# First attention layer with all its products in single-pass parts, query tiles in pairs, and the output product inside the loop

## What was changed

The attention of the first layer is written anew, without a hardware loop. Scores, values, all projections and the output are made of three products of single-pass parts (high with high, high with rest, rest with high). So ScalarE rounds each operand to its high part and VectorE subtracts to get the rest: for q, k, v, transposed probabilities and attention outputs, from PSUM; GpSimd makes the rests of the weights. Query tiles are taken two at a time in the values (256 columns) and the output. The probabilities aren't normalized; ScalarE multiplies the output product of a head by the inverted sum as it keeps it, and GpSimd adds it to x. The gate is multiplied into the output weights, and the biases of v and the output are gathered in one row before the loop, with 16 float32 products. Projections come last in a step, output products ahead of the values; both use bank 7. The weights of v come for two heads at once, those of the output at the very start. The last row sums, norm statistics and scales are placed into the last steps.

The core of the diff, without the removed lines (they are in the code above), the declarations of semaphores, GpSimd's part and the tail:

```diff
 ...
+            sp.dma_start(core.arena[:, 0:16 * D], A["l0_wo"].rearrange("p h d -> p (h d)")).then_inc(core.wo_in, 16)
 ...
+    DUOS = STEPS // 2
+    PER = TILES // 2
     SCALE = float(np.float32(HD) ** np.float32(-0.5))
+    PASSES = ((0, 0), (0, 1), (1, 0))
 ...
+    PLAN = {0: (0, "k1"), 1: (0, "q1"), 2: (0, "v1"), 3: (1, "k0"), 4: (1, "q0"), 5: (0, "v2"), 6: (0, "v3"),
+            8: (1, "k1"), 9: (1, "q1"), 10: (2, "k0"), 11: (2, "q0"), 14: (2, "v0")}
+    groups = [(0, "k0"), (0, "q0"), (0, "v0")]
+    group_at = {}
+    w_uses = [(-1, "group", 0), (-1, "group", 2)]
+    for u in range(STEPS + 3):
+        if u >= 4 and u % 2 == 0:
+            w_uses.append((u, "out", (u - 4) // 2))
+        if u < STEPS and u % 16 in PLAN:
+            b, what = PLAN[u % 16]
+            if u // 16 * 2 + b < HEADS:
+                group_at[u] = len(groups)
+                w_uses.append((u, "group", len(groups)))
+                groups.append((u // 16 * 2 + b, what))
 ...
+        probs = ht[:]
+        kept_out = core.sgn[:].rearrange("p (t d) -> p t d", t=2)
+        h_part = [core.sb(f"h_part{m}", [P, KT, TOKENS], F32R, ctx) for m in range(2)]
+        qk_part = [[core.sb(f"qk_part{b}{m}", [P, 2, KT, HD], F32R, ctx) for m in range(2)] for b in range(2)]
+        wv_part = [core.sb(f"wv_part{m}", [P, KT, 2 * HD], F32R, ctx) for m in range(2)]
+        wo_part = [[core.sb(f"wo_part{b}{m}", [P, D], F32R, ctx) for m in range(2)] for b in range(2)]
+        q = [[core.sb(f"q{b}{m}", [P, TOKENS], F32R, ctx) for m in range(2)] for b in range(2)]
+        k = [[core.sb(f"k{b}{m}", [P, TOKENS], F32R, ctx) for m in range(2)] for b in range(2)]
+        v = [[core.sb(f"v{b}{m}", [P, TILES, HD], F32R, ctx) for m in range(2)] for b in range(3)]
+        pt = [[core.sb(f"pt{b}{m}", [P, TILES, 2 * P], F32R, ctx) for m in range(2)] for b in range(2)]
+        att = [[core.sb(f"att{b}{m}", [P, 2 * P], F32R, ctx) for m in range(2)] for b in range(2)]
+        wq = [core.sb(f"wq{b}", [P, KT * HD + 2], F32, ctx) for b in range(2)]
 ...
         T = [ps[:, 4, :], ps[:, 5, :]]
+        V = ps[:, 6, 0:2 * P]
         W = ps[:, 7, :]
+        def group_bank(n):
+            return T[0] if n == 1 else W
 ...
+            def bank_free(u, kind, n):
+                at = w_uses.index((u, kind, n))
+                if at > 0:
+                    _, last_kind, last = w_uses[at - 1]
+                    if last_kind == "group":
+                        pe.wait_ge(group_kept, last + 1)
+                    else:
+                        pe.wait_ge(out_kept, 2 * last + 2)
+            def group(u, n):
+                h, what = groups[n]
+                c = int(what[1])
+                bank = group_bank(n)
+                if n != 1:
+                    bank_free(u, "group", n)
+                if what[0] == "v":
+                    pe.wait_ge(wv_rest, h // 2 + 1)
+                    pe.wait_ge(h_rest, c // 2 + 1)
+                    for j in range(2):
+                        t = (2 * c + j) * P
+                        for mh, mw in PASSES:
+                            for kk in range(KT):
+                                last = pe.matmul(bank[:, j * 2 * HD:(j + 1) * 2 * HD], h_part[mh][:, kk, t:t + P],
+                                                 wv_part[mw][:, kk, :], start=(mh + mw + kk == 0),
+                                                 stop=(mh == 1 and kk == KT - 1))
                 else:
+                    pe.wait_ge(qk_rest, h + 1)
+                    pe.wait_ge(h_rest, c + 1)
+                    for mw, mh in PASSES:
+                        for kk in range(KT):
+                            last = pe.matmul(bank, qk_part[h % 2][mw][:, "qk".index(what[0]), kk, :],
+                                             h_part[mh][:, kk, c * BANK:c * BANK + BANK],
+                                             start=(mw + mh + kk == 0), stop=(mw == 1 and kk == KT - 1))
                 last.then_inc(projected, 1)
+            def scores(u):
+                h, i = u // TILES, u % TILES
+                b = h % 2
+                if u >= 2:
+                    pe.wait_ge(exped, u - 1)
+                if i % 4 == 0:
+                    pe.wait_ge(group_kept, number[h, f"q{i // 4}"] + 1)
                 n = causal_blocks(i) * P
+                for mq, mk in PASSES:
+                    for c in range(0, n, BANK):
+                        e = min(n, c + BANK)
+                        pe.matmul(S[u % 2][:, c:e], q[b][mq][:, i * P:i * P + P], k[b][mk][:, c:e],
+                                  start=(mq + mk == 0), stop=(mq == 1 and e < n))
+                pe.matmul(S[u % 2][:, n - P:n], core.ident_bf[:], core.causal_bf[:], start=False,
                           stop=True).then_inc(scored, 1)
+            def turn(u):
+                i = u % TILES
+                pe.wait_ge(exped, u + 1)
+                for c in range(chunks[u]):
+                    at = before[u] + c
+                    if at >= 2:
+                        pe.wait_ge(turned_kept, at - 1)
                     for j in range(4 * c, min(4 * c + 4, causal_blocks(i))):
+                        last = pe.transpose(T[at % 2][:, j % 4 * P:j % 4 * P + P], probs[:, u % 2, j * P:j * P + P],
                                             core.ident[:])
                     last.then_inc(turned, 1)
+            def values(d, half):
+                h, a = d // PER, d % PER
+                if half == 0:
+                    if d == 0:
+                        pe.wait_ge(bo_added, 1)
+                    else:
+                        pe.wait_ge(att_kept, d)
+                    pe.wait_ge(turned_kept, before[2 * d + 1] + 1)
+                    pe.wait_ge(group_kept, v_number(h, a // 2) + 1)
+                else:
+                    pe.wait_ge(turned_kept, before[2 * d + 2])
+                    pe.wait_ge(group_kept, v_number(h, a) + 1)
+                for j in range((a + 1) * half, (a + 1) * (half + 1)):
+                    at = P if j == 2 * a + 1 else 0
+                    for mv, mp in PASSES:
+                        last = pe.matmul(V[:, at:], v[h % 3][mv][:, j, :], pt[d % 2][mp][:, j, at:],
+                                         start=(j + mv + mp == 0), stop=(mv == 1 and j == 2 * a + 1))
+                if half == 1:
+                    last.then_inc(valued, 1)
+            def out(u, d):
+                h = d // PER
+                pe.wait_ge(att_kept, d + 1)
+                pe.wait_ge(wo_rest, h + 1)
+                bank_free(u, "out", d)
+                for j in range(2):
+                    for ma, mw in PASSES:
+                        last = pe.matmul(W[:, j * D:(j + 1) * D], att[d % 2][ma][:, j * P:j * P + P],
+                                         wo_part[h % 2][mw][:], start=(ma + mw == 0), stop=(ma == 1))
                 last.then_inc(outed, 1)
+            def constants(heads):
+                for h in heads:
+                    last = pe.matmul(ps[:, 6, 0:D], bias_v[:, h:h + 1].to_broadcast([P, P]), wo[:, h, :], start=(h == 0), stop=(h == HEADS - 1))
+                return last
+            group(-1, 0)
+            group(-1, 1)
+            scores(0)
+            group(-1, 2)
+            pe.wait_ge(core.wo_in, 16)
+            pe.wait_ge(bias_in, 32)
+            constants(range(HEADS)).then_inc(constant, 1)
+            for u in range(STEPS + 3):
+                if u + 1 < STEPS:
+                    scores(u + 1)
+                if u < STEPS:
+                    turn(u)
+                if u >= 4 and u % 2 == 0:
+                    out(u, (u - 4) // 2)
+                if u >= 2 and u % 2 == 0 and u // 2 - 1 < DUOS:
+                    values(u // 2 - 1, 0)
+                if u >= 3 and u % 2 == 1 and (u - 3) // 2 < DUOS:
+                    values((u - 3) // 2, 1)
+                if u in group_at:
+                    group(u, group_at[u])
+            pe.wait_ge(turned_kept, before[STEPS])
+            for i in range(TILES):
+                norm.turn(pe, i, T)
 ...
+            def split_qk(h):
+                b = h % 2
+                if h < 2:
+                    act.wait_ge(core.early_in, 16)
+                else:
+                    act.wait_ge(raw_in[b], 16 * (h // 2))
+                    act.wait_ge(group_kept, number[h - 2, "q1"] + 1)
+                act.activation(wq[b][:, 0:KT * HD + 1], raw[b][:, 0:KT * HD + 1], ACT.Copy,
+                               scale=SCALE).then_inc(q_scaled, 1)
+                act.activation(wq[b][:, KT * HD + 1:KT * HD + 2], raw[b][:, KT * HD + 1:KT * HD + 2],
+                               ACT.Copy).then_inc(q_scaled, 1)
+                act.activation(qk_part[b][0][:, 1], raw[b][:, KT * HD + 2:].rearrange("p (k n) -> p k n", k=KT), ACT.Copy)
+                act.wait_ge(q_scaled, 2 * h + 1)
+                act.activation(qk_part[b][0][:, 0], wq[b][:, 0:KT * HD].rearrange("p (k n) -> p k n", k=KT),
+                               ACT.Copy).then_inc(qk_rounded, 1)
 ...
```

(225 more changed lines are left out.)

284 lines of the change are left out of this document (78 added, 206 removed).

## What the kernel has to compute

```python
q = (query @ w_q + b_q).reshape(B_, T_, 16, 128)      # query is h, 1 x 1024 x 256
k = (query @ w_k + b_k).reshape(B_, T_, 16, 128)
v = (query @ w_v + b_v).reshape(B_, T_, 16, 128)
logits = jnp.einsum('bthd,bThd->bhtT', q, k) * jax.lax.rsqrt(jnp.float32(128))
logits = logits - 10000000000.0 * (1.0 - mask)         # causal
weights = jax.nn.softmax(logits, axis=-1)
attn = jnp.einsum('bhtT,bThd->bthd', weights, v).reshape(B_, T_, 2048)
out = attn @ w_o + b_o
...
h = _layernorm(x, axis=-1) * (1 + ca) + sa
x = x + ga * _L0_attn_ref(h, ...)
```

## Where the time went without the edit

| what | value |
| --- | --- |
| median of three runs | 1715.42 us |
| time of the profiled execution | 1714.46 us |
| its span in the trace | 1712.8 us |
| TensorE (PE) busy | 1466.1 us, 86% |
| VectorE (DVE) busy | 1026.5 us, 60% |
| ScalarE (ACT) busy | 537.6 us, 31% |
| GpSimd (POOL) busy | 221.1 us, 13% |
| ScalarE keeps a half of k, 128x512 from PSUM (L547) | 687 ns each |
| VectorE keeps a half of q, 128x512 from PSUM (L619) | 745 ns each |
| first instruction of the next stage (feed-forward, after this attention) | 572.2 us |

### Its profile

The page is one execution under the profiler, slowest core; times in us unless marked ns, Lnnn a source line. Parts: engine busy times, 40 slices in busy tenths (PEclk is TensorE's granted clock), DMA queues, the critical chain, the costliest instruction groups (busy, mean ns, idle before and its releaser), DMA issues. The chain is left out here.

```text
span 1712.8 us, 23749 instructions
## 1 busy us (share of the span) xinstructions
PE 1466.1 (86%) x8010; PEld 1127.1 (66%) x8010; DVE 1026.5 (60%) x2226; ACT 537.6 (31%) x1220; POOL 221.1 (13%) x341
## 2 busy tenths in 40 slices
PE   6999999999999838608999999998989899898026
PEld 4788888888878726404777777776876566685014
DVE  3676666666672431164887878777243478542794
ACT  3333333333320102104444444434021355422401
POOL 1000000000000061362111211112000000000120
PEclk9999999999999775758999999999989999899557
DMA  4000000000000314502000000000210200000000
GB/s 176 13 19 9 9 18 9 18 9 18 0 19 2 145 35 143 199 14 71 22 7 1 28 1 22 0 1 1 93 56 0 83 1 1 13 1 25 0 0 25
DMA packets 17194, 56.10 MB, mean 33 GB/s; under 512 B 3946, under 2 KB 7866, under 8 KB 15968
## 3 DMA queue, kind: packets, MB, share of 16 engines
q1 hardware_dynamic: 10976, 47.96, 8.1%
q0 software_dynamic: 3840, 5.14, 0.9%
q10 hardware_dynamic: 2304, 2.10, 0.4%
HBM read 51.10 MB, written 9.44 MB: 35 GB/s over the span
## 5 line engine op out<-in xcount | busy, mean ns | idle before, releaser
L555 ACT ACTIVATE arena<-acc,nmax 128x128 f32<-128x128 f32 (+7 forms) x128 | 94.8, 741 | 280.0 <-DVE nmax L632 260.0
L477 PE MATMUL acc<-arena,v 128*128 128x128 f32 x1152 | 149.3, 275 | 0.0
L632 DVE TENSOR_REDUCE nmax<-acc 128x1 f32<-128x128 f32 (+7 forms) x128 | 96.8, 756 | 85.7 <-PE acc L456 84.0
L477 PEld LDWEIGHTS acc<-arena,v 128*128 128x128 f32 x1152 | 143.1, 192 | 5.0 <-issue 0.2
L455 PE MATMUL acc<-kt,arena 128*128 128x512 f32 (+3 forms) x384 | 145.2, 487 | 0.0
L180 ACT ACTIVATE ht<-acc,modc 128x128 f32<-128x128 f32 x128 | 49.5, 454 | 276.7 <-PE acc L170 276.2
L1422 PE MATMUL acc<-v,xn 128*128 128x256 f32 x576 | 135.3, 380 | 0.3 <-ACT o L1527 0.3
L1520 ACT ACTIVATE arena<-acc,nmax 128x256 f32<-128x256 f32 (+7 forms) x128 | 94.3, 739 | 109.0 <-DVE nmax L1639 108.5
L1422 PEld LDWEIGHTS acc<-v,xn 128*128 128x128 f32 x576 | 108.3, 190 | 15.8 <-ACT o L1527 0.5
L1392 PE MATMUL acc<-k,wmod 128*128 128x512 f32 (+3 forms) x288 | 109.9, 503 | 4.3 <-ACT arena L1520 2.4
L1639 DVE TENSOR_REDUCE nmax<-acc 128x1 f32<-128x256 f32 (+7 forms) x128 | 95.0, 755 | 29.4 <-PE acc L1393 23.2
(11 more groups left out here) (335 smaller groups left out, 2864.0 us busy)
## 6 DMA issues: line engine op xcount, KB each, us to landing
wexp<-in_l_wexp SPq DMA_DIRECT2D x16, 768.0 KB, 5.3
wmod<-in_wmod SPq DMA_DIRECT2D x4, 1536.0 KB, 7.6
early<-in_l_wqkv SPq DMA_DIRECT2D x14, 385.0 KB, 3.0
wo<-in_l_wo SPq DMA_DIRECT2D x2, 2048.0 KB, 7.9
arena<-in_arena SPq DMA_DIRECT2D x1, 3072.0 KB, 12.8
arena<-in_arena SPq DMA_DIRECT2D x1, 2310.0 KB, 8.6
slots_in<-zero SPq DMA_DIRECT2D x4, 512.0 KB, 13.3
rows<-slots_in ACTq DMA_DIRECT2D x16, 128.0 KB, 2.1
```

The source lines that it names most:

```text
L477: last = pe.matmul(V[:, (i % 4) * P:(i % 4) * P + P], v[b][:, j, :], probs_t[:, s % 2, j, :], start=(j == 0), stop=(j == causal_blocks(i) ...
L555: act.activation(probs[:, s % 2, 0:n], S[s % 2][:, 0:n], ACT.Exp, bias=nmax[:, s % 2:s % 2 + 1], accum_out=rsum[:, s % 2:s % 2 + 1]).then_ ...
L632: dve.tensor_reduce(nmax[:, s % 2:s % 2 + 1], S[s % 2][:, 0:n], AX_X, ALU.max, negate=True).then_inc(maxed, 1)
```

## Timing with the edit

Change in run time: +1.5%.

The kernel after the change takes 1740.07 us (median of four runs, 1737.94 to 1743.66), against 1715.55 us before; the ratio is 1.0147 with a 95% interval of 1.0126 to 1.0168. It is slower by 24.5 us. The direction is the forecast one and the time lies within 1700 to 1830, but the forecast loss was 65 us, more than twice the measured one.

What follows compares the result with a forecast made beforehand. TensorE was taken to bound the stage before; after, a chain of waits gives 590 us for all heads, plus 15 start and 10 tail: 615 against 525, or 1805 us, lowered to 1780, range 1700 to 1830.

Steps and rivals of the forecast that it cites:

- TensorE bounds the kernel before: Attention stage before the change: TensorE is busy 235 of 236 us, and one head passes in 29.4 us.
- The change takes TensorE's own work down to 26 us a head: Single-pass products of scores, values, projections, output, plus transposes and masks: 26 us a head, 420 for 16, against 525 before.
- Two evictions of each product and one bank for projections and outputs: Every product needs ScalarE's high part, then VectorE's rest; bank 7 serves projections and outputs in turn, so projections stand behind output eviction.
- The chain of two steps: Kept groups, maxima, exponentials, copies, one projection and hand-overs in series: 10.3 us per two steps, against 6.8 of TensorE work.
- The stage takes 615 us against 525: Whole attention stage: 590 us for all heads, plus 15 at the start and 10 of tail, against 525 before.
- Start and tail after the change: Outside the head loop: constants and splits at the start add 15 us, the short tail 10.
- The discount of 25 us on the chain: Going from the chain's 1805 us to the predicted 1780, since the chain assumes each engine always caught at its worst place.
- The way to the other side: Waits overlap other steps, TensorE stays near 26 us a head: stage about 445 us, kernel about 1635; faster had chance 0.23.

## Review

### Why the direction was right and the size wrong

The main cause of the loss is the output product inside the loop. Taken out of the loop it leaves a kernel of 1639.0 us (one run) against 1740.1, so it costs 101 us there; behind the loop, before the change, the products took 57 us. Half of the 101 us goes with the hand-over of PSUM bank 7: with the same products on TensorE but without ScalarE's copies of their results, and without the wait of the next projection group for them, the kernel took 1690.5 us, and the 26 us that projection groups waited for the copies in 100 to 500 us were gone. The other half is mostly the products' own time, 51 us. So the output loses about 44 us by its place in the loop, and the rest of the stage, measured without the output and so without the division by the row sums that sits in its copies, is only 15 us shorter than before. With the output behind the loop and the rest of the attention as changed, it took 1700.1 us, less than the 1714.5 of the kernel before on the same chip (though that run leaves out the division by the row sums and the storing of the attention outputs).

Point by point:

- **TensorE bounds the kernel before: right.** Its busy time was 399.0 us in 100 to 500 us. Any wait added to it is time lost.
- **The change takes TensorE's own work down to 26 us a head: right in sign, under-sized.** With all waits of the stage taken away, TensorE took 465.0 us for the 16 heads, 29.1 a head. The forecast took a product's time by its columns, from the pace of those of 512. Narrow ones don't follow it: those of 256 columns take 0.117 to 0.12 us, those of 128 columns 0.12 in the values and 0.10 in the scores. By columns they would be 0.107 and 0.053. So halving the width of 256 gains little. A group of six products of 512 columns takes 1.44 us from its start to the next product, where 3072 columns at that pace are 1.28. The Trainium skill, TensorE: Matmul & The Clock Gate, section LDWEIGHTS (loading the stationary operand), gives the time of a weight load as its columns divided by 1.2, which is 107 ns for 128. The trace nearly agrees for products of 256 columns, each with its own weight load: 0.112 us is the least distance of two of them. It doesn't agree for all of 128 columns, as behind some of these the next product starts after 0.06 us.
- **Two evictions of each product and one bank for projections and outputs make TensorE wait: right, and it is the main term.** The waits of the loop are 543.0 - 465.0, 78 us; 39 of them stand ahead of projection groups and 27 ahead of output products, the two kinds that share bank 7. In 100 to 500 us projection groups waited 26 us for the output copies; with these copies ahead of the exponentials 10 us, and the kernel took 1720.1 us in place of 1740.1.
- **The chain of two steps takes 10.3 us, and 16 steps 74, so 37 a head: this is the step that failed.** The two steps took 9.0 us, 16 steps 68.1, and a head 34.0. Each operation had nearly the duration that was used (maximum 0.95, exponential 0.90, output copies 0.83 us, and the two kept groups, one of v and one of k, 2.8 for 2.9), but the links were laid end to end with 1.0 us of hand-overs. In the trace the next operation of an engine starts up to 0.1 us ahead of the listed end of the one before, and most hand-overs hide in that: the two exponentials with their reads held ScalarE for 1.7 and not 2.1 us, and 0.3 us of hand-overs were left. That is 1.1 of the 1.3 us. How the surplus of 6 us spreads over the 16 steps is open: only these two were followed, and the 74 itself was less than eight such pairs (82). The forecast had 11 us of waits a head; 4.9 were there (78 / 16).
- **So two errors had opposite signs.** Work was 3 us a head too small, waits 6 us a head too large; together 3 us a head, some 45 us for the loop (590 against 545).
- **The stage takes 615 us against 525: the 525 was wrong too.** Before the change the stage lasts 544 us in all (28.0 to 572.3); the 525 left out its start and its tail, while the 615 had both in it: 19 us. Start and tail after the change are 28 us (573 less 545) where 25 were forecast: parts of h and of the weights delay the first product by 4.2 us, the bias row takes 8.3, and the tail behind the last output product 8.2 where it was 5.0. So of the forecast 90 us of loss, 29 came: 45 too many for the loop, 19 for start and tail before, 3 too few for start and tail after. The discount of 25 us on the chain pointed the right way and was too small.
- **The way to the other side, that waits overlap, TensorE stays near 26 us a head and the kernel takes 1635: it didn't come about, and it couldn't have.** TensorE's work alone is 29.1 us a head; without the 78 us of waits the kernel would take about 1662 us, an estimate from 1740.1. With the output products in place and their copies gone it took 1690.5 us, already less than the kernel before.

In sum, by TensorE's time through the stage: 60 us of work saved (539.1 to 479.5), 78 us of waits in the loop, and 11 us at the start and the tail (4.2 before the first product, 3.2 behind the last, and 3.3 between) make 29 us, as the end of the stage shows.

### What to carry to other kernels

When a serial stage at the end is folded into a pipelined loop, count not its products but the buffers it needs there. Here the wait for a PSUM bank turned a saving of 60 us of TensorE's work into a loss: an eviction placed behind a long operation in an engine's queue holds the bank for that operation too (moving it ahead of the exponential gained 20 us), so place the copy that frees the contended buffer first. And estimate narrow products from a run of narrow products, since the pace of wide ones doesn't scale down.

### What the runs showed that wasn't expected

- A projection group in 12 products of 256 columns and one in 6 of 512 take the same time with TensorE run without waits, both 1.44 us to the start of the next product, though the first has twice as many weight loads. It is at 128 columns, in the tails of the scores (0.10 us each) and in the last block of the values (0.12), that narrow products cost more than their share of columns.
- The part of the kernel that no edit touches, from the end of the stage to the last instruction, isn't constant: it took 1140.5 us in both kernels of the comparison, but 1132.9 us in the profiled execution of the kernel with the bias row of one head (mean granted clock 0.919) and 1147.1 us in that of the kernel whose output products nobody keeps (0.904). A difference of 7 us in the stage can't be told by the whole time of a few runs; by the end of the stage it can be read.
